# Counting clamped edges: signs written by ScalarE in place of VectorE's one-hots of lanes

## What was changed

ScalarE writes, for each edge column, sign(lane index - lane of the edge + 0.5), which is -1 below the edge's lane and +1 from it on, as 128 contiguous bfloat16 values, and these are the weights of the counting matmul. The table in PSUM then holds, for each lane and block, a sum of signs; one more matmul at the end, with a matrix that has 0.5 on the diagonal, -0.5 beside it and 0.5 in one corner, turns the sums into counts. The lane buffers are three in place of two, ScalarE's signs of a chunk stand two chunks after it in its order, and the loops over batches 13 to 19 are unrolled on TensorE and ScalarE (on VectorE the loop stays).

```diff
-        iota_lane = sb("iota_lane", [P, P, HG], BF16)
+        iota_lane = sb("iota_lane", [P, P], BF16)
...
-        hot_lane = psb("hot_lane", [P, 2, P, HG], BF16)
+        side_lane = psb("side_lane", [P, NSIDE, HG, P], BF16)
+        step_lane = psb("step_lane", [P, P])
+        sided = psb("sided", [P, NBLK])
...
-            yield from step(v.tensor_copy(lane_bf[:, :], work), VC / 2)
+            yield from step(v.tensor_scalar(lane_edge[:, :], work, -1.0, 0.5, ALU.mult, ALU.add), VC / 2)
@@ TensorE
                         pe.wait_ge(s_hot, g0 + idx + 1)
+                        pe.wait_ge(s_side, g0 + idx + 1)
                         for j in range(HG):
-                            mm = nc.tensor.matmul(hist_ps[:, :], hot_lane[:, idx % 2, :, j], hot_blk[:, idx % 2, :, j],
+                            mm = nc.tensor.matmul(hist_ps[:, :], side_lane[:, (g0 + idx) % NSIDE, j, :],
+                                                  hot_blk[:, idx % 2, :, j],
                                                   start=False, stop=False, skip_group_check=True)
...
-                with pe.Fori(0, (NB - 1 - HIST_FROM) // 2) as k:
-                    body(k * 2 + HIST_FROM, 1, (k * (2 * HIST_N), HIST_N))
-                    body(k * 2 + HIST_FROM + 1, 0, (k * (2 * HIST_N) + HIST_N, HIST_N))
-                body(NB - 1, 1, ((NB - 1 - HIST_FROM) * HIST_N, HIST_LAST))
+                for i in range(HIST_FROM, NB):
+                    body(i, i % 2, ((i - HIST_FROM) * HIST_N, HIST_N if i < NB - 1 else HIST_LAST))
...
                 tail(NB, 0)
+                pe.wait_ge(s_cum, 1)
+                nc.tensor.matmul(hist_ps[:, :], step_lane[:, :], sided[:, :], start=True, stop=True).then_inc(s_clamp, 1)
@@ ScalarE (every load_span of its body becomes load)
+                def sides(i, c):
+
+                    if c < 0:
+                        i, c = i - 1, c + NCH
+                    if not isinstance(i, int) or i < HIST_FROM:
+                        return
+                    g0, n = (i - HIST_FROM) * HIST_N, HIST_N if i < NB - 1 else HIST_LAST
+                    for g in range(g0 + c * n // NCH, g0 + (c + 1) * n // NCH):
+                        act.wait_ge(s_hist, max(g - NSIDE, -1) + 3)
+                        for j in range(HG):
+                            ins = nc.scalar.activation(side_lane[:, g % NSIDE, j, :], iota_lane[:, :], ACT.Sign,
+                                                       bias=lane_edge[:, g * HG + j:g * HG + j + 1])
+                        ins.then_inc(s_side, 1)
+
+                def load(i, c):
+                    load_span(act, i, c, (2, 3))
+                    sides(i, c - SIDE_LAG)
...
-                batches(act, body, tail)
+                for i in range(3):
+                    body(i, i % 2)
+                with act.Fori(0, (HIST_FROM - 3) // 2) as k:
+                    body(k * 2 + 3, 1)
+                    body(k * 2 + 4, 0)
+                act.wait_ge(s_z, 1)
+                for i in range(HIST_FROM, NB):
+                    body(i, i % 2)
+                tail(NB, 0)
@@ VectorE
-                        v.tensor_tensor(hot_lane[:, idx % 2, :, :], lane_bf[:, key].unsqueeze(1).broadcast_to([P, P, HG]),
-                                        iota_lane[:, :, :], ALU.is_equal)
                         v.tensor_tensor(hot_blk[:, idx % 2, :, :],
                                         blk_bf[:, key].unsqueeze(1).broadcast_to([P, NBLK, HG]),
                                         iota_tail[:, :, :], ALU.is_equal).then_inc(s_hot, 1)
...
                     dve.wait_ge(s_hist, 2 + VC // HG)
+                    v.tensor_copy(sided[:, :], hist_ps[:, :]).then_inc(s_cum, 1)
+                    dve.wait_ge(s_clamp, 1)
                     v.tensor_copy(clamp_count[:, :], hist_ps[:, :])
```

More of the change, by code:

```diff
@@ L130, in adj_ffn_kernel @@
     HIST_N = 26
+    NSIDE = 3
+    SIDE_LAG = 2
     HIST_LAST = VC // HG - (NB - 1 - HIST_FROM) * HIST_N
@@ L193, in adj_ffn_kernel @@
         tri = psb("tri", [P, P])
-        hot_lane = psb("hot_lane", [P, 2, P, HG], BF16)
+        side_lane = psb("side_lane", [P, NSIDE, HG, P], BF16)
+        step_lane = psb("step_lane", [P, P])
+        sided = psb("sided", [P, NBLK])
         hot_blk = psb("hot_blk", [P, 2, NBLK, HG], BF16)
-        lane_bf = psb("lane_bf", [P, VC], BF16)
+        lane_edge = psb("lane_edge", [P, VC])
         blk_bf = psb("blk_bf", [P, VC], BF16)
@@ L211, in adj_ffn_kernel @@
         s_hot = psem("onehots_ready")
+        s_side = psem("lane_sides_ready")
+        s_cum = psem("cumulated_counts_ready")
+        s_clamp = psem("clamped_counts_ready")
         s_hist = psem("onehots_used")
@@ L287, in prep_steps @@
                                                    op0=ALU.mult, op1=ALU.add), VC)
-            yield from step(v.memset(hot_lane[:, 0, :, 0], 0.0))
+            yield from step(v.memset(side_lane[:, 0, 0, :], 0.0))
             yield from step(v.memset(hot_blk[:, 0, :, 0], 0.0))
@@ L400, in adj_ffn_kernel @@
             s_empty = sem("lists_emptied")
+            s_step = sem("steps_ready")
             s_w = sem("weights_loaded")
@@ L444, in _ @@
                                allow_small_or_imprecise_dtypes=True).then_inc(s_pool, 1)
-                nc.gpsimd.iota(iota_lane[:, :, :], [[1, P], [0, HG]], base=0, channel_multiplier=0,
+                nc.gpsimd.iota(iota_lane[:, :], [[1, P]], base=0, channel_multiplier=0,
                                allow_small_or_imprecise_dtypes=True).then_inc(s_pool, 1)
@@ L460, in _ @@
                 pool.nop().then_inc(s_const, 1)
+                nc.gpsimd.memset(step_lane[:, :], 0.0).then_inc(s_step, 1)
+                for k, (value, base, pitch) in enumerate(((0.5, 0, -1), (-0.5, 1, -1), (0.5, -(P - 1), -P))):
+                    pool.wait_ge(s_step, k + 1)
+                    nc.gpsimd.affine_select(out=step_lane[:, :], in_=step_lane[:, :], compare_op=ALU.not_equal,
+                                            fill=value, base=base, pattern=[[pitch, P]], channel_multiplier=1
+                                            ).then_inc(s_step, 1)
                 nc.gpsimd.memset(onesb[:, :], 1.0).then_inc(s_pool, 1)
@@ L821, in _ @@
                 pe.wait_ge(s_z, 1)
-                nc.tensor.matmul(hist_ps[:, :], hot_lane[:, 0, :, 0], hot_blk[:, 0, :, 0], start=True, stop=False,
+                nc.tensor.matmul(hist_ps[:, :], side_lane[:, 0, 0, :], hot_blk[:, 0, :, 0], start=True, stop=False,
                                  skip_group_check=True).then_inc(s_hist, 2)
-                with pe.Fori(0, (NB - 1 - HIST_FROM) // 2) as k:
-                    body(k * 2 + HIST_FROM, 1, (k * (2 * HIST_N), HIST_N))
-                    body(k * 2 + HIST_FROM + 1, 0, (k * (2 * HIST_N) + HIST_N, HIST_N))
-                body(NB - 1, 1, ((NB - 1 - HIST_FROM) * HIST_N, HIST_LAST))
+                for i in range(HIST_FROM, NB):
+                    body(i, i % 2, ((i - HIST_FROM) * HIST_N, HIST_N if i < NB - 1 else HIST_LAST))
                 pe.wait_ge(s_left, 1)
@@ L879, in body @@
                     for c in range(0, 5):
-                        load_span(act, i, c, (2, 3))
+                        load(i, c)
                     if not first:
@@ L883, in body @@
                     root(0, 1 if first else i * 2)
-                    load_span(act, i, 5, (2, 3))
+                    load(i, 5)
                     normalize(u, xt[:, par, :, :], 0, 1 if first else i * 2).then_inc(s_u, 1)
                     for c in range(6, 9):
-                        load_span(act, i, c, (2, 3))
+                        load(i, c)
                     act.wait_ge(s_ut, i + 1)
@@ L910, in tail @@
                 def tail(i, par):
+                    for c in range(SIDE_LAG):
+                        sides(i, c - SIDE_LAG)
                     relu(i, 1)
```

## The program it belongs to

```python
x = x + _L0_gnn_ref(_layernorm(x), item_feat, adj, W_item, b_item, W_user, b_user)   # relu(adj @ h + b)
src = jnp.concatenate([edge_index[0], loops])
dst = jnp.concatenate([edge_index[1], loops])
e = leaky_relu(a_src[src] + a_dst[dst])
e_max = segment_max(e, dst); ee = exp(e - e_max[dst]); denom = segment_sum(ee, dst)
agg = segment_sum(h[src] * (ee / denom[dst])[:, :, None], dst)
```

## Where the time went without the edit

| | before |
|---|---|
| time, median of 3 (lowest to highest) | 2729.09 us (2725.62 to 2729.93) |
| the profiled execution: its time / its span | 2727.74 us / 2725.9 us |
| PE busy | 2323.7 us (85%) |
| VectorE (DVE) busy | 2214.0 us (81%) |
| ScalarE (ACT) busy | 483.7 us (18%) |
| GpSimd (POOL) busy | 1064.9 us (39%) |
| first and last counting matmul (L744) start at | 1141.2 us, 1834.7 us |

### One profiled run, no edit

One profiled execution on the slowest core, in us unless ns is written; L12 is line 12 of the kernel. 1 busy time (PEld: TensorE's weight loads), 2 busy tenths in 40 slices (PEclk: granted clock), 3 DMA queues, 4 the chain that ended last, 5 costly groups with the idle time before them and its releaser, 6 DMA issues. The chain is left out here.

```text
span 2725.9 us, 35188 instructions
## 1 busy us (share of the span) xinstructions
PE 2323.7 (85%) x10079; PEld 1299.3 (48%) x10079; DVE 2214.0 (81%) x4111; ACT 483.7 (18%) x777; POOL 1064.9 (39%) x1007
## 2 busy tenths in 40 slices
PE   4489889999999999999999999992677777787776
PEld 4133334443444334465565565681345555555544
DVE  8799999998989999777677677773678888888873
ACT  3000000000000000000000000001444444444431
POOL 6300000000000000677777777606777776666200
PEclk9699999999999999999999999995788888888887
DMA  5699999999999999988888878754122222212200
GB/s 129 166 263 280 245 252 272 274 289 272 294 276 261 272 256 278 267 204 205 209 204 200 222 195 199 176 117 99 30 53 42 49 56 55 56 32 55 50 16 11
DMA packets 872050, 468.66 MB, mean 172 GB/s; under 512 B 83233, under 2 KB 863601, under 8 KB 871362
## 3 DMA queue, kind: packets, MB, share of 16 engines
q1 hardware_dynamic: 444386, 246.59, 36.5%
q10 hardware_dynamic: 396192, 211.20, 30.0%
q0 software_dynamic: 31296, 8.92, 3.5%
HBM read 449.33 MB, written 17.20 MB: 171 GB/s over the span
## 5 line engine op out<-in xcount | busy, mean ns | idle before, releaser
L782 PE MATMUL acc<-turned,h_items 128*128 128x512 f32 (+1 forms) x3120 | 1388.1, 595 | 76.5 <-DVE turned L1004 75.6
L782 PEld LDWEIGHTS acc<-turned,h_items 128*128 128x128 f32 x3120 | 582.3, 194 | 769.9 <-issue 578.4
L1004 DVE STREAM_TRANSPOSE turned<-raw 128x2048 f32<-128x2048 f32 (+3 forms) x360 | 877.0, 2436 | 50.7 <-DMA raw<-in_adj_dram 35.3
L697 POOL DMA_INDIRECT edge_lists<-pay,slot x480 | 493.4, 1028 | 1033.3 <-DVEq L357 870.7
L1250 POOL DMA_INDIRECT gath<-node_table,source x480 | 495.5, 1032 | 202.1 <-issue 143.6
L1614 DVE CUSTOM_DVE_ANT_0 junk<-as_rows,maskT 128x384 bf16<-128x384 f32 x640 | 323.8, 553 | 98.2 <-PE as_rows L1286 95.4
L970 DVE TENSOR_TENSOR hot_lane<-lane_bf,iota_lane 128x1024 bf16<-128x1024 bf16 x184 | 124.5, 677 | 169.8 <-PE hist_ps L744 169.5
L1318 PE MATMUL hid<-yTu,w_sb 128*128 128x512 f32 (+1 forms) x320 | 197.6, 704 | 66.0 <-ACT hidden L1469 65.8
L744 PEld LDWEIGHTS hist_ps<-hot_blk,hot_lane 128*128 128x128 bf16 x1472 | 212.5, 146 | 64.2 <-issue 55.1
L744 PE MATMUL hist_ps<-hot_blk,hot_lane 128*128 128x80 bf16 x1472 | 240.3, 329 | 0.0
L1286 PE MATMUL as_rows<-asT,part_sel 96*128 96x384 bf16 x640 | 195.4, 372 | 23.1 <-DVE mx L1614 22.1
(11 more groups left out here) (253 smaller groups left out, 1674.3 us busy)
## 6 DMA issues: line engine op xcount, KB each, us to landing
raw<-in_adj_dram SPq DMA_DIRECT2D x456, 256.0 KB
raw<-in_adj_dram ACTq DMA_DIRECT2D x456, 256.0 KB
raw<-in_adj_dram ACTq DMA_DIRECT2D x228, 320.0 KB
raw<-in_adj_dram SPq DMA_DIRECT2D x228, 320.0 KB
lane_bc<-edge_lanes SPq DMA_DIRECT2D x20, 768.0 KB, 5.1
edge_lists<-pay,slot POOLq DMA_INDIRECT x480
gath<-node_table,source POOLq DMA_INDIRECT x480
x_rows<-x ACTq DMA_DIRECT2D x20, 256.0 KB
```

Source lines behind the costliest of these rows:

```text
L697: nc.gpsimd.indirect_dma_start(lists, bass.IndirectOffsetOnAxis(ap=slot[:, j:j + 1], axis=0), pay[:, j:j + 1], None, bounds_check=NBLK * C ...
L782: mm = nc.tensor.matmul(acc[par][:, 0:cols], h_items[:, COFF[c] + b, :], t[:, 0:cols // 32, b, :], start=False, stop=False, skip_group_che ...
L1004: v.transpose(turned[:, c % NT, 0:n].rearrange("p (g w) -> p g w", g=groups), span[:, 0:groups, piece * nb * 32:(piece + 1) * nb * 32]).th ...
```

## Measured

Run time went up by 2.1%.

| | before | after |
|---|---|---|
| time, median of 4 (lowest to highest) | 2727.36 us (2719.12 to 2729.93) | 2783.91 us (2770.89 to 2791.66) |
| ratio after / before | | 1.0208, 95% interval 1.0162 to 1.0254 |
| the profiled execution: its time / its span | 2727.74 us / 2725.9 us | 2791.66 us / 2789.9 us |
| PE busy | 2323.7 us | 2335.1 us |
| VectorE (DVE) busy | 2214.0 us | 2108.8 us |

The kernel became 2% slower. The last row already says where to look: the counting ends 65 us later, but it also starts 70 us later.

What follows compares the result with a forecast made beforehand. PE was taken to bound the counting batches; six batches times 10 us, less some ScalarE waits and a 1 us added end step, gave about 50 us gained: 2680 us, range 2640 to 2750.

Steps and rivals of the forecast that it cites:

- the stages ahead of the counting: Batches before the seven counting batches: the prediction gave no term for them, only gains in the counting and an added end step.
- The term of the gain: Counting matmuls: side-by-side weights load in 94 ns, not 146, saving about 0.05 us each, 208 per batch, 10 us per batch.
- ScalarE can follow: Counting batches: Sign writes at 0.32 us take 67 us per batch, 89 us with other work and DMA issues, under 94.
- In the last batch: Last counting batch, shorter, 28 groups: ScalarE should limit there, so no gain was counted.
- The way to the slower side: Counting: Sign takes 0.417 us, ScalarE needs 109 us per batch, kernel ends near 2765 us; slower by over 0.2% had 0.25.
- VectorE's relief in the counting: Counting: VectorE loses 0.67 us per group of eight columns but waits for PE anyway, so alone worth almost nothing.
- PE limits the counting: Last seven batches of the first pass, about 104 us each: PE is the limit, VectorE waits 126.5 us for its counting matmuls.
- The end of the pass can use a gain: End of first pass: lists wait from 1767 us, and GpSimd's next step at 1841.8 us waits for the pass to end.

## Afterwards

### Why the prediction was wrong

**The step that failed: the stages ahead of the counting were put at no change, and no reason was given.** The forecast added up what the change does in the seven counting batches and at the end, 2680 us in all, and had no term for the thirteen batches before them. These became 73 us longer, and the kernel took 2783.9 us. The cause: the change alters the sizes of tiles ahead of the buffer that the loads of adj write, and the buffer's rows of 512 bytes, which had started at multiples of 256 bytes in a partition, started 192 bytes past one. Packets of 512 bytes then took a median of 38 ns instead of 27. In batches 1 to 12 there is little slack (before the change, VectorE was busy 866 and PE 840 of the 900 us from 150 to 1050 us), and there VectorE waited 79.3 us for DMA instead of 22.4 us. With 64 unused bytes ahead of that buffer in the unchanged kernel, and nothing else, the time rose from 2725.1 to 2795.8 us; with 64 unused bytes in the changed kernel it fell from 2783.9 to 2714.4 us. The two differences, 70.7 and 69.6 us, agree, so this one cause carries the whole loss: the 56.6 us that the change cost are these 69.6 us less its own small gain of 10.8 us, to within the 2 us by which the kernel before differed between the two sets of runs. Moving the buffer by 4096 bytes changed nothing (ratio 1.0008, 0.9991 to 1.0025).

The Trainium skill, page "DMA: Bandwidth & Descriptors", section "How a descriptor splits into AXI transactions", says that a descriptor is split into transactions of 256 bytes, and that a transaction may read less than that but must start at a multiple of 256 bytes, so that the first one of an unaligned descriptor also fetches bytes that nobody uses. By that rule I estimate two transactions for a row of 512 bytes that starts on a multiple of 256, and three for one that starts anywhere else. The trace agrees in kind for the side that is written: a median of 27 ns at a multiple of 256, 35 ns at 128 past one, 36 ns at 64 past one, 38 ns at 192 past one (300 to 900 us). The rows of adj that are read lie 40000 bytes apart in every one of these kernels. That the split is the mechanism of these writes is not shown by any run here, and the longer time cannot be a fixed price of each packet: in the counting stretch a quarter of them took 27 ns or less at every start.

**The term of the gain was about seven times too large: 0.05 us saved per counting matmul.** The forecast took the pitch of 0.148 us for the 146 ns of the weight load, and expected it to fall to the 94 ns of a load whose columns lie side by side. The load did fall, to 95 ns at its shortest, but the pitch fell only to 0.141 us. With the moving operand side by side as well, and the same weight loads, the pitch fell to 0.036 us: the moving operand, read at a stride of eight elements, was a second limit right below the first. Whether the load or the moving operand set the 0.148 us of the kernel before stays open, since no run has strided weights with a moving operand side by side. The duration shown for a load is no measure of the pitch: with the matmuls 0.036 us apart, loads of 95 ns and more overlap one another, and their median was 100 ns there and 116 ns beside matmuls 0.141 us apart. The expected 10 us per batch were 1 to 2 us. The stage from batch 13 to the last counting matmul shrank by 8.3 us in all, and with the load buffer on its old grid the change is worth 10.8 us (ratio 0.9960, 0.9945 to 0.9975) where about 50 us were forecast; 1472 matmuls at 0.007 us less give 10.3 us of them.

The Trainium skill, page "SBUF — State Buffer", section "Door 1: The DMA port swizzle", notes that SBUF is read in lines of 16 bytes and that each access that crosses to a new line is penalised. The trace agrees with the penalty: at a stride of 16 bytes each of the 80 bfloat16 columns is in another line and the product took 0.141 us, side by side 0.036 us. The same note gives 8 bfloat16 elements as how far one can stride for free; here a stride of 8 was not free. No other stride was run, so where the cost begins is not shown.

**ScalarE can follow: right.** The forecast put a Sign write at 0.32 us, below the 0.417 us of an activation with scale and bias; eight took 2.45 us, 0.31 us each. In the counting, ScalarE waited for PE (104.5 us from 1230 to 1740 us), and PE never for ScalarE beyond 0.3 us. The 89 us per batch that the forecast gave ScalarE were rather too many: with the moving operand side by side the batches took 81 to 87 us, and TensorE waited 14.6 us in all for the Signs. In the last batch, too, where ScalarE was forecast to limit, PE did (busy 83.5 of 85 us); no gain came there, as forecast, but not for the reason given. The way to the slower side that was named, a Sign at 0.417 us, did not happen: that the kernel came out slower bears out nothing of it.

**VectorE's relief in the counting is worth almost nothing: right.** VectorE's busy time fell by 105 us over the whole kernel, and it waited for PE instead: 254.8 us for the counting matmuls after, 169.5 us before. The 10.3 us of the matmuls account for the gain without it.

**PE limits the counting: right.** PE was busy 505.6 of the 510 us from 1230 to 1740 us after the change, 506.0 before.

**The end of the pass can use a gain: right up to a bound.** In the changed kernel with the buffer back on its grid and the moving operand side by side, the counting ended 117 us earlier than without the latter; the pass then waited 67 us for the lists of edges that GpSimd scatters, and 52 us reached the end.

### What to carry to other kernels

When a diff resizes or adds on-chip tiles, work out where the buffers that large transfers write start afterwards, in bytes of the partition; a stage whose instructions are untouched can change by that alone, and a small unused tile that brings the start back to where it was within 256 bytes tells it in one run. Equal numbers for a weight load and a matmul's pitch don't say which holds which, nor what other limit lies right below: change the layout of one operand at a time. Compare the start times of the stages before the busy times, since they tell at once that a loss arose ahead of the changed code.

### What the runs showed of the hardware that was not expected

- DMA rows of 512 bytes written to SBUF: a median of 27 ns per packet at starts on a multiple of 256 bytes, 35 ns at 128 past one, 36 and 38 ns at 64 and 192 past one (300 to 900 us of each trace, 251 to 273 GB/s moved). Rows of 640 bytes: 32 to 34 ns when they start 0 or 128 past a multiple of 256, 41 to 42 ns when they start 64 or 192 past one. In the counting stretch of the unchanged kernel, at 203 to 206 GB/s, the medians of the rows of 512 bytes were 27 ns at a multiple of 256 and at 128 past one, and 29 ns at 64 past one.
- A product of 128 x 128 weights with 80 bfloat16 columns at the full granted clock (0.99 in the stretch): 0.141 us each with the columns at a stride of 16 bytes, 0.036 us with them side by side; weight loads of 128 bfloat16 columns beside them took at least 141 ns at a stride of 16 bytes and at least 95 ns side by side.
- VectorE's comparison of 640 bfloat16 elements took 0.48 us with both operands read at successive places along the innermost dimension, and 0.81 us with one operand repeated along it.
